# Decay rows of groups 1 to 7 read from 16 copies in DRAM instead of one row

### What is the reference?

```python
dt_p = softplus(dt + dt_bias)          # 64 heads
dA = exp(dt_p * -exp(A_log))
def step(state, inp):                  # over the sequence
    state = state * dA_t[..., None, None] + dtx_t[..., None] * B_t[:, :, None, :]
    y_t = einsum('bhpn,bhn->bhp', state, C_t)
...
out = einsum('bli,di->bld', gated_and_normed(y), out_proj_w)
x = x + out * silu(ffn(xn))            # ffn: weights quantised to NF4 and back
```

### What does the change do?

After the stores that are there already, SyncE stores all decay rows once more, 16 times each, into two new tensors in DRAM: `dat_copies` and `exc_copies`, one row of copies for each c in 0 to 15, each row longer than its data by 1,088 elements. Group 0 loads as before. For groups 1 to 7 the load of `dab` takes for partitions 8c to 8c+7 the row of copy c, and the load of `exc` for each 4 partitions of a half. SyncE waits for the stores of the copies before the first such loads; VectorE waits for them too in its last step of group 0.

```diff
+COPIES, COPY_PAD = 16, 1088
...
+            def of_copies(src, parts):
+                n = src.shape[-1]
+                return src.rearrange("c (o n) -> c o n", o=1).to_broadcast([COPIES, parts // COPIES, n])
+
+            def copied(ap):
+                return ap.rearrange("h (o t) -> h o t", o=1).to_broadcast([ap.shape[0], COPIES, P])
+
+            def store_copies():
+                for a in range(OT):
+                    sp.dma_start(dat_of(slice(0, HEADS), a).rearrange("c h t -> h c t"), copied(rows[:, 0, a])).then_inc(rows_st, 16)
+                for a in range(OT):
+                    for r in range(2):
+                        to = exc_of(a, r).rearrange("c g (j t) -> (g j) c t", t=P)
+                        sp.dma_start(to, copied(rows[r:HEADS:2, 1, a])).then_inc(exc_st, 16)
...
             def load_dab(g, v):
                 n = OT * g + v
                 after(sp, scan_done, n - 1)
-                sp.dma_start(dab[:, v, :], dat_dram[v, g * HPG:(g + 1) * HPG, :].rearrange("h t -> (h t)").partition_broadcast(P)).then_inc(dab_ld[v], 16)
+                if g == 0:
+                    src = dat_dram[v, 0:HPG, :].rearrange("h t -> (h t)").partition_broadcast(P)
+                    sp.dma_start(dab[:, v, :], src).then_inc(dab_ld[v], 16)
+                else:
+                    sp.wait_ge(rows_st, 16 + 16 * OT)
+                    src = dat_of(slice(g * HPG, (g + 1) * HPG), v).rearrange("c h t -> c (h t)")
+                    sp.dma_start(dab[:, v, :], of_copies(src, P)).then_inc(dab_ld[v], 16)
...
             def load_exc(g, v):
...
+                if g > 0:
+                    sp.wait_ge(exc_st, 64 * OT)
                 for r in range(2):
-                    sp.dma_start(exc[r * HD:(r + 1) * HD, v, :], exc_dram[v, r, g].partition_broadcast(HD)).then_inc(exc_ld[v], 16)
+                    to = exc[r * HD:(r + 1) * HD, v, :]
+                    if g == 0:
+                        sp.dma_start(to, exc_dram[v, r, g].partition_broadcast(HD)).then_inc(exc_ld[v], 16)
+                    else:
+                        sp.dma_start(to, of_copies(exc_of(v, r)[:, g], HD)).then_inc(exc_ld[v], 16)
...
             load_exc(0, 1)
+            store_copies()
             load_dab(1, 0)
...
                 if g == 0:
+                    dve.wait_ge(rows_st, 16 + 16 * OT)
+                    dve.wait_ge(exc_st, 64 * OT)
                     dve.tensor_scalar(kept.sacc[:, v, :], p_ou[:], rs[:, v:v + 1], None, ALU.mult).then_inc(add_done, 1)
```

More of the change, by code:

```diff
@@ L465, in load_raw, with main_phase @@
         eng.dma_start(raw_view(kept, k, f), src).then_inc(kept.raw_ld[i][f % AHEAD], 16)
-def main_phase(nc, kept, codes, ins, dat_dram, exc_dram, dq_dram, out_dram):
+def main_phase(nc, kept, codes, ins, dat_dram, exc_dram, dat_copies, exc_copies, dq_dram, out_dram):
     EX_PER, EX_FROM = 3, NF - MT
@@ L687, in _, with dat_of, exc_of @@
         def _(sp):
+            def dat_of(heads, v):
+                return dat_copies[:, 0:OT * HEADS * P].rearrange("c (a h t) -> c a h t", a=OT, t=P)[:, v, heads]
+            def exc_of(v, r):
+                return exc_copies[:, 0:OT * HEADS * P].rearrange("c (a r g n) -> c a r g n", a=OT, r=2, g=GROUPS)[:, v, r]
+            def of_copies(src, parts):
[10 more added lines that the diff above has]
+                        sp.dma_start(to, copied(rows[r:HEADS:2, 1, a])).then_inc(exc_st, 16)
             @of_groups
@@ L2043, in program @@
         dat, exc = dram("dat", [OT, HEADS, P]), dram("exc", [OT, 2, GROUPS, XT * P])
+        copies = dram("dat_copies", [COPIES, OT * HEADS * P + COPY_PAD]), dram("exc_copies", [COPIES, OT * HEADS * P + COPY_PAD])
         dq = dram("dq_down", [P, DOWN_BLOCKS * BLK]), dram("dq_rows", [P, (NF - 1) * TILE_BLOCKS * BLK])
@@ L2046, in program @@
         norm_phase(nc, kept, codes, ins)
-        main_phase(nc, kept, codes, ins, dat, exc, dq, out)
+        main_phase(nc, kept, codes, ins, dat, exc, *copies, dq, out)
 def kernel(**inputs):
```

### What does the profiler show before the change?

The page is one execution under the profiler, slowest core; times in us unless marked ns, Lnnn a source line. Parts: engine busy times, 40 slices in busy tenths (PEclk is TensorE's granted clock), DMA queues, the critical chain, the costliest instruction groups (busy, mean ns, idle before and its releaser), DMA issues.

```text
span 554.9 us, 6875 instructions; the slowest of 8 cores (536.6 to 554.9 us)
## 1 busy us (share of the span) xinstructions
PE 491.3 (89%) x2192; PEld 324.8 (59%) x2192; DVE 440.4 (79%) x587; ACT 380.3 (69%) x545; POOL 232.6 (42%) x168
## 2 busy tenths in 40 slices
PE   4992997998998999999999899988978996985895
PEld 3541455654744754664574465547656795975884
DVE  3696899998999979979978996999987842746543
ACT  2489587967874987789598588879997663651211
POOL 2200346524753724653380365148336105965000
PEclk9997798999989899989989998999888997995899
DMA  6926693995877594896679559749947399900001
GB/s 165 308 101 167 153 206 89 172 223 123 248 200 133 168 267 137 182 232 218 123 203 224 172 142 273 191 95 207 302 138 172 134 263 263 316 0 1 1 2 38
DMA packets 35779, 93.65 MB, mean 169 GB/s; under 512 B 5648, under 2 KB 11408, under 8 KB 34336
## 3 DMA queue, kind: packets, MB, share of 16 engines
q1 hardware_dynamic: 28976, 61.92, 42.5%
q0 software_dynamic: 4608, 16.12, 15.6%
q10 hardware_dynamic: 2160, 15.17, 7.0%
HBM read 68.36 MB, written 8.72 MB: 139 GB/s over the span
## 4 chain that ended last, share of the span: by engine, by line
PE 45%; DVE 25%; issue 10%; DMA 9%; ACT 5%; SPq 4%; POOL 1%; DVEq 0%; ACTq 0%; POOLq 0%
PE m_p_in L1717 22%; DVE m_cv L951 7%; DVE q_acc L304 5%; PE m_p_ou L1717 5%; PE m_p_bg L61 3%; DMA m_dn<-in_dn 3%; PE m_p_turn L61 2%; DMA q_acc<-q_left 2%; DVE q_max L259 2%; DMA k_raw<-dq_rows 2%; PE m_p_st L1903 2%; PE m_p_in L61 2%; PE m_p_turn L1748 2%; PE m_p_ou L1903 2%; DMA m_dab<-dat 2%
## 5 line engine op out<-in xcount | busy, mean ns | idle before, releaser
L1717 PE MATMUL m_p_in<-m_xn,m_w 128*128 128x512 f32 (+2 forms) x640 | 237.9, 525 | 10.9 <-DVE m_cv L951 10.1
L1717 PEld LDWEIGHTS m_p_in<-m_xn,m_w 128*128 128x128 f32 x640 | 126.6, 205 | 96.5 <-issue 86.2
L287 ACT ACTIVATE q_left<-q_count 128x1024 f32<-128x1024 int8 (+2 forms) x112 | 111.8, 1016 | 7.4 <-DMA q_acc<-q_left 6.3
L280 ACT ACTIVATE q_count<-q_w 128x1024 int8<-128x1024 f32 (+2 forms) x112 | 112.0, 1012 | 0.0
L951 DVE SCALAR_TENSOR_TENSOR m_cv<-m_p_in,m_cp,m_cv 128x511 f32<-128x511 f32 (+2 forms) x144 | 98.3, 699 | 15.2 <-ACT m_cv L1408 14.0
L1408 ACT ACTIVATE m_cv<-m_p_in,m_cp 128x512 f32<-128x512 f32 (+1 forms) x48 | 35.4, 738 | 58.6 <-PE m_p_in L1717 57.0
L304 DVE TENSOR_TENSOR q_acc<-q_acc,q_left 128x1024 f32<-128x1024 f32 (+2 forms) x48 | 60.9, 1295 | 0.0
L272 POOL TENSOR_TENSOR q_w<-q_w,q_inv 128x2048 f32<-128x2048 f32 (+2 forms) x8 | 30.3, 3793 | 59.6 <-DVE q_inv L266 59.6
L310 POOL DMA_DIRECT2D q_acc<-q_left x32 | 28.1, 890 | 64.2 <-DVE q_acc L304 29.7
L1717 PE MATMUL m_p_ou<-m_ow,m_y 128*128 128x512 f32 x112 | 50.4, 593 | 0.1
L318 POOL TENSOR_TENSOR q_acc<-q_acc,q_unit 128x1024 f32<-128x1024 f32 (+2 forms) x16 | 37.4, 2346 | 14.4 <-DMA q_acc<-q_left 14.4
(11 more groups left out here) (224 smaller groups left out, 804.8 us busy)
## 6 DMA issues: line engine op xcount, KB each, us to landing
m_w<-in_w SPq DMA_DIRECT2D x40, 512.0 KB, 9.9
q_acc<-q_left POOLq DMA_DIRECT2D x20, 512.0 KB, 5.0
m_dab<-dat SPq DMA_DIRECT2D x16, 512.0 KB, 12.7
m_ow<-in_ow SPq DMA_DIRECT2D x14, 512.0 KB, 11.4
q_w<-in_w ACTq DMA_DIRECT2D x5, 1024.0 KB, 9.9
dq_rows<-q_acc ACTq DMA_DIRECT2D x5, 1024.0 KB, 6.3
k_raw<-dq_rows SPq DMA_DIRECT2D x20, 256.0 KB, 8.9
m_exc<-exc SPq DMA_DIRECT2D x32, 128.0 KB, 10.7
```

The costliest lines, as they stand in the source:

```text
L280: act.activation(self.slot(self.count, m, self.counts), self.half(self.w, m), ACT.Relu, bias=offset, scale=slope).then_inc(self.counted, 1)
L287: act.activation(self.slot(self.left, m, self.ring), self.slot(self.count, m, self.counts), ACT.Relu, bias=self.both[self.pair(m)], scale= ...
L1717: last = pe.matmul(out, stat(k), mov(k), start=(k == 0), stop=(k == KD - 1))
```

### What were the times without the change?

| | |
|---|---|
| time, median of 3 runs | 559.71 us (558.29 to 559.81) |
| the profiled execution | 556.7 us, span of its slowest core 554.9 us |
| spans of the 8 cores | 536.6 to 554.9 us |
| PE, DVE, ACT, POOL busy | 89%, 79%, 69%, 42% of the span |
| chain that ended last | PE 45%, DVE 25%, issue 10%, DMA 9% |
| DMA | 93.65 MB in 35,779 packets |

### Faster or slower?

New time over old: 1.0074, so slower.

| | before | after |
|---|---|---|
| time, median of 20 runs | 559.52 us | 562.02 us |
| ratio, with its 95% interval | | 1.0074 (1.0046 to 1.0103) |
| DMA packets, MB | 35,779, 93.65 | 39,972, 95.76 |
| ScalarE's `q_left` waiting for `q_acc`, 70 to 104 us, on the 8 cores | 0 to 1.2 us | 4.2 to 8.2 us |

The kernel became slower, by 0.74% or about 4 us, where 557.7 us was forecast. The profiled execution after has a span of 558.3 us.

The account below looks back on a forecast made before the run. The prediction took TensorE to bound the kernel from group 1 on. From 559.7 us it subtracted 3 for quicker loads and added 1 for the stores: about 557.7 us, range 552 to 563.

Parts of the forecast that it names:

- the 1 us lost by the stores: Start of group 1: its first loads wait for the stores, slack takes most of this, and about 1 us is lost.
- the 3 us to be gained: Groups 1 to 7: quicker transfers return part of TensorE's 2.2 us idle in group 1, tenths in each later group.
- TensorE bounds the groups: From group 1 on: TensorE busy 43.83 of 46.00 us in group 1's stretch, 45.34 of 46.00 in a later one.
- Loads from copies are quicker: Groups 1 to 7: loads spreading one row cost about 75 ns of one engine per KB, others 57; copies may close this.
- copies save 12 us of all 16 engines: Groups 1 to 7: 11 MB of decays save some 200 us of one engine, 12 us of all 16, over about 300 us.
- VectorE's two waits for decays: VectorE waits for decays 4.2 us in all; the larger wait belongs to group 0, so little lies on the path.
- The stores take an estimated 7.5 us of all engines: Before group 1: 2 MB in 4,096 pieces of 512 B take 7.5 us at 57 ns per KB, perhaps more.
- some 20 us of slack: Group 1's first loads, issued at about 50 us, land some 13 us later; the scan needing them starts at 84.94.
- The way to the other side: Slow stores hold SyncE's order; group 1's decays and weights come 5 us late, TensorE stands still: 562 us; slower had 0.26.

Follow-up runs that it names:

- The two runs with other numbers: Against the kernel before: nothing stored, groups 1 to 7 load wrong decays out of the projection's weights; from 16 rows 557.79 us (1.0044), from a single row 561.30 us (1.0062).

### Why was the prediction wrong?

**The main cause.** The forecast was 2 us faster; the kernel became about 4 us slower. It loses time where group 1 starts, in the 34 us after 82 us, through the stores of the copies. With the stores alone, every load as before, the kernel took 559.17 us against 555.11, a ratio of 1.0073, where the whole change gave 1.0074. SyncE issues six stores between 52 and 68 us in place of group 1's loads. The last of the stores and the loads behind them then move 2.24 MB from 68 to 88 us on the slowest core, where SyncE's queue had moved 0.52, and these are the microseconds in which the NF4 coder, which quantises feed-forward weights beside the recurrence, makes its first accumulating transfers on the same 16 engines. Those land in 8.8 and 9.3 us instead of 5.1 and 7.7; ScalarE, which had waited for them 0 to 1.2 us on the 8 cores, waits 4.2 to 8.2 us; through VectorE's program order the convolution's taps come late, and TensorE's stretch there takes 36.5 us on the mean core instead of 33.8. Of these 2.7 us, 1.1 are idle time of TensorE (5.0 us instead of 3.9); the rest stands beside a lower clock: 0.56 and 0.58 granted from 92 to 100 us on the slowest core, where 0.87 and 1.00 had been granted. When the stores alone were moved to 67 us, right into the coder's transfers, TensorE idled 10.9 us there and the loss grew to 2.2%.

The Trainium skill, "DMA: Bandwidth & Descriptors", section "Issuing engines are not separate DMA queues", says that transfers started by different engines run on the same 16 DMA engines and interleave there. The traces agree: with SyncE's queue at 2.24 MB in place of 0.52 from 68 to 88 us, GpSimd's queue, which carries the coder's transfers, moved 1.70 MB in place of 1.90, and with the stores put there, 1.20 MB.

Two terms of the sum failed: the 1 us lost by the stores, which were priced at one consumer alone, and the 3 us to be gained, which no run shows. Point by point:

- *TensorE bounds the groups, so quicker loads can give back little.* Right. In the later group it was busy 45.34 of 46 us before and after.
- *Loads from copies are quicker.* Right: on the slowest cores the load of the decay matrix (`dab`) landed in 9.9 us instead of 12.7, and SyncE's queue fell from 42.5% to 39.2% of the engines. The estimate that copies save 12 us of all 16 engines is of the right size in one pair of runs on one chip: with the stores late, SyncE's queue took 224 us of them with loads from copies and 236 with loads from single rows. The two runs with other numbers, on two chips, differ by 4 us (218 and 222).
- *About 3 us come back from TensorE's idle time in group 1's stretch.* Not seen. That idle time did go (46.00 of 46 us busy instead of 43.83), but it was little to begin with: from 100 to 146 us the kernel before idled 2.2 and 2.9 us on two cores and 0 to 1.1 on the other six. On the slowest cores it came back ahead, 6.1 us from 84 to 96 us instead of 3.6, and the granted clock was 0.95 instead of 1.00. Of VectorE's two waits for decays, 4.2 us in all, the prediction gave the larger to group 0; both were group 0's, which loads as before. With the stores made late, at 67 us, the kernel took 1.0218 of the time before with loads from copies and 1.0221 with single rows.
- *The stores take an estimated 7.5 us of all engines.* Right in size. The 4,096 packets of 512 B took 115 us of one engine on core 4, summed over the trace, and 115/16 is 7.2 us.
- *Group 1's scan has some 20 us of slack, so about 1 us is lost.* This is the step that failed most. The slack was there, and the scan did not wait: VectorE's waits for decays stayed at 4.0 us. But the slack was measured against one consumer only. The stores and the delayed loads took DMA engines away from another queue, GpSimd's, which had no slack in just those 20 us, and the cost was about 4 us and not 1. The profile before had a sign of it: its chain runs through one of the coder's transfers for 13.26 us, at 112.91 us.
- *The way to the other side: group 1's decays and weights come late while TensorE stands still, 562 us.* The time came out (562.02 us), by luck: loads did come late behind the stores, but TensorE stood still for the coder's transfers and not for the decays.

What stays open is how the loss divides. With group 1's `dab` loads made late and nothing stored, the ratio was 1.0017 (0.9985 to 1.0050). What is left of the 0.73% belongs to the stores' own packets and to the weights behind them, which no run told apart at the first place. Nor is the clock's part sure: with other numbers as decays and nothing stored, the same stretch took 1.2 to 1.4 us longer at a granted clock of 0.93 and 0.91 instead of 0.96, with no more idle time. Only 2.7 of the about 4 us (2.6 to 5.8 by the interval) stand in this stretch, and single profiles do not tell what later groups add or give back, as their granted clock differs from run to run by more than that. No run made the stores at a place where they meet none of the coder's transfers.

### What carries over to other kernels?

A transfer off the critical path is priced at every queue that shares the DMA engines while it runs: read the queues of that window, and ask whose transfers are there and who waits for them, not only whether its own consumer has slack. A quicker load gains little where the engine that bounds the stage hardly waited for it. And moving a burst into a gap of the engine that issues it is no remedy if that gap is another queue's busy time: here, with the stores at 67 us, it tripled the loss.

### What did the runs show of the hardware?

- One row in DRAM read by all partitions lands somewhat later than 16 copies of it. On the mean of the 8 cores' medians, for loads issued after 90 us, 512 KB of `dab` took 12.7 us before and 11.5 with the change, 12.9 and 12.0 with the stores late, 13.4 and 12.6 with other numbers; 128 KB of `exc` took 9.2 and 7.8, 9.2 and 8.0, 9.7 and 8.6. The weights that share the queue landed sooner too (7.4 and 6.0, 7.0 and 6.1, 7.1 and 6.2). Single cores differ by more: 11.2 to 13.3 us before for all their `dab` loads.
- Stores of many small pieces hold SyncE's program, but not for a fixed time: two of 512 KB in 512 B pieces took 6.53 us to issue at 52 us and 1.34 us at 67 us, the four of 256 KB behind them 9.55 and 17.68. Two `dab` loads of 512 KB took 2.29 to 3.95.
- With other numbers as decays and no other change in the work, the kernel took 0.44% longer with loads from 16 rows and 0.62% with a single row (lower bounds of the intervals 1.0008 and 0.9996, so the second is not clear of noise). The median granted clock of cores 4 to 7 was 0.930 and 0.921 where the kernel before on the same chips had 0.936 and 0.931; but with the right numbers and the stores alone it was 0.932 beside 0.936. That the data is the reason was not tried further.
